# A recurrent mixer with attention and experts on eight cores: one projection, four product blocks and one set of transposes change places

### Which function is being tuned?

```python
# x: (8, 1024, 128), float32
def _lru_forward(x, ...):                  # linear recurrence with complex decay lam
    u = einsum('btd,edh->ebth', x, W_in) + b_in          # u[0], u[1]: state projections
    uc = complex(gamma * u[0], gamma * u[1])
    h = associative_scan(h[t] = lam * h[t-1] + uc[t])
    out = Re(h) @ W_mid[0] - Im(h) @ W_mid[1] + biases + u[2]
    y = gelu(out @ w1_w + w1_b) @ w2_w + w2_b + out
    return layernorm(y) * ln_g + ln_b
def _ffn(x, ...):
    q, k, v = layernorm(x) @ qkv           # attention over the 8 sequences of a time step
    attn = softmax(mask(q @ k / sqrt(8))) @ v    # causal: sequence s sees 0..s; 16 heads of 8
    h = x + attn @ proj
    l2 = layernorm(h)
    gates = top2(softmax(l2 @ router))
    return h + sum_e gates[e] * (gelu(l2 @ w1[e]) @ w2[e])     # 8 experts, 128 -> 256 -> 128
x = layernorm(x + _lru_forward(x))
x = layernorm(x + _ffn(x))
```

### What was edited?

The fourth state projection gets the bank pair of half 0, and all four are issued first; the waits on `rotate_in` follow the banks. The tile of sequence 6 (7 blocks) goes from GpSimd to VectorE; of the second half GpSimd keeps sequences 4 and 5 (5 + 6 = 11 blocks). On ScalarE `evac_ln(1)` moves ahead of `normalise_x1(0)`. On TensorE the second half's transposes of xh2 and its routing move one expert later, with ScalarE's evacuation.

```diff
-        u_bank = [(bank[1][2], bank[1][3]), (bank[0][3], bank[1][3])]
+        u_bank = [(bank[1][2], bank[1][3]), (bank[0][2], bank[0][3])]
...
-        POOL_S = [(0, 1), (4, 5, 6)]
-        DVE_S = [(2, 3), (7,)]
+        POOL_S = [(0, 1), (4, 5)]
+        DVE_S = [(2, 3), (7, 6)]
...
             scores_sums(1, 0)
+            scores_sums(1, 1)
             scores_pool_sum(1, 0)
+            residual(0)
             scores_pool_sum(1, 1)
-            residual(0)
-            scores_pool_sum(1, 2)
             scores_shift(1)
...
             normalise_xh(1)
+            evac_ln(1)
             normalise_x1(0)
-            evac_ln(1)
             exp_scores(0)
...
             normalise_xh2(1)
+            gelu_expert(0, 6)
             evac_l2(1)
-            gelu_expert(0, 6)
             gelu_expert(0, 7)
...
             def project_in(q, part):
-                if part and q:
-                    pe.wait_ge(rot_done, q)
...
             def mix_skip(q):
-                pe.wait_ge(rot_done, 1)
+                pe.wait_ge(rot_done, 2 - q)
...
             def mlp_in(q):
-                pe.wait_ge(rot_done, 2)
+                pe.wait_ge(rot_done, 2 - q)
...
             project_in(1, 0)
+            project_in(1, 1)
             pe.wait_ge(ident_ready, 1)
...
-                if j == 4:
-                    project_in(1, 1)
...
-            experts(0, 4, 5)
+            experts(0, 4, 6)
             transpose_xh2(1)
-            experts(0, 5, 6)
+            experts(0, 6, 7)
             route(1)
-            experts(0, 6, NE)
+            experts(0, 7, NE)
```

### Where does the old version spend its time?

One profiled execution on the slowest core, in us unless ns is written; L12 is line 12 of the kernel. 1 busy time (PEld: TensorE's weight loads), 2 busy tenths in 40 slices (PEclk: granted clock), 3 DMA queues, 4 the chain that ended last, 5 costly groups with the idle time before them and its releaser, 6 DMA issues.

```text
span 153.3 us, 1835 instructions; the slowest of 8 cores (150.1 to 153.3 us)
## 1 busy us (share of the span) xinstructions
PE 120.1 (78%) x558; PEld 85.6 (56%) x558; DVE 101.8 (66%) x337; ACT 61.6 (40%) x135; POOL 58.0 (38%) x59
## 2 busy tenths in 40 slices
PE   0564999999999974737270499999999999999920
PEld 0312444444444634626150377999889889999920
DVE  2899990789989996768999779923223396003482
ACT  3015011910003148386511855556863157763300
POOL 6000006093000028280994099633755905440011
PEclk9996599999999999555555556999999999999995
DMA  4899999200000000000000000000000000200002
GB/s 69 211 309 312 336 345 325 124 0 0 0 0 4 0 0 2 0 0 0 2 0 0 0 0 4 0 0 0 2 4 0 0 2 4 68 0 0 0 0 68
DMA packets 4041, 8.41 MB, mean 55 GB/s; under 512 B 448, under 2 KB 1472, under 8 KB 3776
## 3 DMA queue, kind: packets, MB, share of 16 engines
q1 hardware_dynamic: 4032, 8.31, 17.6%
HBM read 7.78 MB, written 0.52 MB: 54 GB/s over the span
## 4 chain that ended last, share of the span: by engine, by line
PE 58%; DVE 17%; issue 9%; ACT 9%; POOL 2%; DMA 1%; POOLq 1%; DVEq 0%; ACTq 0%
PE sums L938 17%; PE rest L1040 12%; PE sums L1025 5%; PE rest L954 4%; PE sums L1026 4%; PE sums L1027 4%; DVE scores L574 3%; ACT xprev L804 2%; PE rest L991 2%; DVE prod L222 2%; PE rest L961 1%; DMA vecs<-vecs_dram 1%; DVE etmp L395 1%; DVE prod L232 1%; PE rest L978 1%
## 5 line engine op out<-in xcount | busy, mean ns | idle before, releaser
L1040 PEld LDWEIGHTS rest<-ew,xprev 128*128 128x128 f32 x240 | 29.0, 192 | 1.2
L1040 PE MATMUL rest<-ew,xprev 128*128 128x128 f32 x240 | 29.0, 275 | 0.0
L938 PE MATMUL sums<-xprev,tableT 128*128 128x512 f32 x56 | 27.3, 636 | 0.0
L288 POOL TENSOR_TENSOR rs<-var_eps,minus_half 128x4 f32<-128x4 f32 x10 | 10.1, 1011 | 43.3 <-DVE var_eps L539 43.3
L847 ACT ACTIVATE xprev<-sums 128x512 f32<-128x512 f32 x32 | 18.2, 608 | 12.2 <-PE sums L1027 11.8
L660 DVE SCALAR_TENSOR_TENSOR z<-rest,gates,z 128x128 f32<-128x128 f32 x28 | 8.0, 344 | 20.9 <-PE rest L1040 20.9
L938 PEld LDWEIGHTS sums<-xprev,tableT 128*128 128x128 f32 x56 | 11.2, 208 | 11.9 <-issue 11.9
L1025 PE MATMUL sums<-l_high,ew_low 128*128 128x512 f32 x32 | 14.9, 465 | 0.2 <-POOL l_low L320 0.2
L315 POOL TENSOR_TENSOR z<-z,post 128x512 f32<-128x512 f32 x8 | 10.1, 1269 | 10.5 <-ACT post L839 10.5
L1026 PE MATMUL sums<-l_low,ew_high 128*128 128x512 f32 x32 | 13.5, 422 | 0.0
L1027 PE MATMUL sums<-l_high,ew_high 128*128 128x512 f32 x32 | 13.4, 420 | 0.0
(11 more groups left out here) (163 smaller groups left out, 213.7 us busy)
## 6 DMA issues: line engine op xcount, KB each, us to landing
xprev<-xprev_dram SPq DMA_DIRECT2D x14, 256.0 KB, 9.2
ew<-ew_dram SPq DMA_DIRECT2D x2, 1024.0 KB, 14.8
xT<-xT_dram SPq DMA_DIRECT2D x2, 256.0 KB, 4.9
x_in<-x_dram SPq DMA_DIRECT2D x1, 512.0 KB, 10.4
out<-z SPq DMA_DIRECT2D x4, 128.0 KB, 1.8
mixw<-mixw_dram SPq DMA_DIRECT2D x1, 384.0 KB, 9.6
win<-win_dram SPq DMA_DIRECT2D x1, 192.0 KB, 8.6
attw<-attw_dram SPq DMA_DIRECT2D x1, 164.0 KB, 10.4
```

Source lines behind the costliest of these rows:

```text
L288: g.tensor_tensor(rs[:, n, half(q)], var[:, half(q)], minus_half[:], ALU.pow).then_inc(rstd_sem, 1)
L938: last = t.matmul(bank[q][part], tableT[:, j, part, :], xprev[:, q, j, :], start=(j == 0), stop=(j == NCH - 1))
L1040: last = t.matmul(moe_bank(q, e, n)[:, cols(n)], hT[:, q, e % 2, f, cols(n)], ew2[:, e, f, :], start=(f == 0), stop=(f == NF - 1))
```

### What were the times without the change?

| what | value |
|---|---|
| time, median of 3 runs (lowest to highest) | 154.29 us (153.94 to 154.3) |
| time of the profiled execution | 155.12 us |
| span of core 3, the slowest, in that execution | 153.3 us |
| spans of cores 0 to 7 | 151.9, 150.2, 151.6, 153.3, 150.1, 151.2, 152.6, 151.9 us |
| mean granted TensorE clock, cores 0 to 7 | 0.884, 0.884, 0.884, 0.854, 0.894, 0.905, 0.876, 0.883 |
| TensorE busy, core 3 | 120.1 us (78%) |
| VectorE busy, core 3 | 101.8 us (66%) |
| ScalarE busy, core 3 | 61.6 us (40%) |
| GpSimd busy, core 3 | 58.0 us (38%) |
| TensorE idle ahead of the second half's transposes of xh2 (111.44 us) | 0.55 us |

### What was expected?

TensorE was taken to bound the front and, from 89.64 us, the experts, with VectorE and ScalarE between 60 and 90 us. For the slowest core -3.5 + 2.4 - 0.55, about -1.6 us, gave 152.7 us, range 151.2 to 154.6.

### Did it help?

New time over old: 1.0124, so slower.

The changed kernel takes 156.34 us (median of 4 runs, 155.59 to 156.9) against 154.3 us (median of 4, 153.94 to 154.98): a ratio of 1.0124, 95% interval 1.0068 to 1.018. It is slower by 1.2%, clear of the noise, though by less than 2%. The profiled execution took 156.2 us; its slowest core, core 1, has a span of 154.4 us. A "median core" is the median span over the cores that remain, 24 to 56 spans for each kernel.

The account below looks back on a forecast made before the run.

Parts of the forecast that it names:

- about 1.3 us more: Second half's attention, before the first residual: VectorE's extra product (7/8 of 1.33 us) and reordered sums add about 1.3 us.
- The gates: Among the experts: the gates come about 0.5 us later against the experts, and their slack should take it.
- The late exponential: First half on ScalarE: four normalisations now precede the exponential VectorE waits for, starting near 71.65 not 70.53 us, 1.1 us lost.
- The later transposes: Among the experts: one expert later, TensorE no longer waits 0.55 us for the second half's normalised tile.
- The front: Projections and prefix products on TensorE: 3.5 us gained on slow cores, 0.9 us on those that never lost the clock.
- the 0.55 us of the end: Expert stage: the gain counted for TensorE no longer waiting for the second half's normalised tile, 0.55 us.
- The other side that I had named: Slower case: remaining idle still costs clock, late gates stall ScalarE's activations; front gives 0.9, rest costs 2.5, 155.5 us; chance 0.18.

### Why was the prediction wrong?

I forecast 152.7 us, in a range of 151.2 to 154.6, with a chance of 0.70 for faster; it became 156.34 us. The main cause is the division of the attention's products. Moving the tile of sequence 6, 7 blocks, from GpSimd to VectorE made the way from VectorE's first product of the second half to the first residual 6.82 us long, where it was 4.08 us. With that division alone put back, the median core (the median of the cores' spans) fell from 153.4 to 150.15 us and the kernel took 153.49 and 153.71 us in two executions; with that division alone put into the kernel before, the median core rose from 151.95 to 154.95 us.

**The step that failed: "about 1.3 us more" for VectorE's extra product and its sums.** It was 2.74 us more. I scaled the product by its blocks, 7/8 of 1.33 us, and its sums by theirs, and held that nothing on this path waited for GpSimd. The sums were right: 2.94 us and not 2.81. The product took 2.69 us. In these rows the products on VectorE and on GpSimd did not run at the same time. GpSimd's products of 5 and 7 blocks took 1.53 and 2.09 us before, so I estimate 1.8 us for one of 6 blocks; it took 2.78 us. VectorE's first product ended at 75.7 us, 1.1 us after GpSimd's had started at 74.62 us: for that long GpSimd's stood. Then it held VectorE up in turn. VectorE's second product started at 75.66 us, GpSimd's ended at 77.4 us, and 77.4 us plus the 1.06 us that 7 blocks cost VectorE alone (an estimate: 3 blocks took 0.56 us, 4 blocks 0.69 us, so 0.13 us for each) gives 78.5 us; it ended at 78.35 us. Two products that only shared their speed would both have become longer. But VectorE's first, which ran beside GpSimd's for 1.1 us, took 1.32 us, where by the same estimate its 8 blocks are worth 1.2. With a sum put between VectorE's two products, the second took 1.45 us and the residual came 1.1 us earlier. The Trainium skill, SBUF — State Buffer, section "SBUF: two separate sides", says that VectorE and GpSimd share a pair of ports as an exclusive lock, for the whole of an instruction, also where a VectorE instruction has two inputs in SBUF. The traces agree: the products, with two inputs, stood 1.0 to 1.6 us, and a sum, with one, took 1.22 us beside GpSimd's product and 1.22 us after it.

The trace of before showed this and I passed over it. Its core 3 has GpSimd's products of 5, 6 and 7 blocks, in three narrow windows of the timeline:

```profile
74.78 1.53 POOL L222 TENSOR_TENSOR prod<-qk 128x640 f32<-128x640 f32 x1
...
76.27 2.79 POOL L222 TENSOR_TENSOR prod<-qk 128x768 f32<-128x768 f32 x1
...
79.02 2.09 POOL L222 TENSOR_TENSOR prod<-qk 128x896 f32<-128x896 f32 x1
```

A tile that costs more than a larger one on the same engine is a tile that stood still. There it cost nothing, since the waiting was on GpSimd's side and ended before VectorE needed the tile.

**The gates: "their slack should take" the delay.** I put the delay at 0.5 us against the experts, and its size was right: from the first expert product to the gates it was 8.6 to 8.7 us on all cores, and 8.2 to 8.3 us on seven of eight before (7.4 us on core 3). The slack did not take it everywhere. On six of eight cores TensorE stood 0.2 to 0.7 us for activations that ScalarE does behind the gates; before, one core stood 0.17 us. The delay is no larger because VectorE had been held up before as well. The second half's value products on VectorE went from 2.94 us to 5.90 us, but a tiny copy of the routing no longer stands beside GpSimd's products. Core 4 before and after:

```profile
91.28 2.51 DVE L652 COPY winners<-top 128x8 f32<-128x8 f32 x1
```

```profile
96.46 0.17 DVE L652 COPY winners<-top 128x8 f32<-128x8 f32 x1
```

With the division put back TensorE stood on two of four cores, and the stretch from the first expert to the end was 0.4 us shorter. That the late gates are all of this 0.4 us is argued, not shown: with the evacuation put back and the gates as late as in the changed kernel, two of four cores stood 0.9 us and two not at all, and the stretch was 63.8 to 64.2 us on all four.

**The late exponential: right on the median core.** I had it 1.1 us later. The gap was 0.5 to 1.3 us by core, and with the evacuation alone put back it was 0.04 us and the median core 1.2 us shorter. The two times of that kernel, 156.08 and 156.49 us, show no gain.

**The later transposes: right, and taken back.** The wait of 0.55 us ahead of them was gone, as forecast. The stretch from the first expert to the end still had the same 63.7 us on the slowest cores, where I had counted 0.55 us less. Compared at the same division, the gain is there: with the old division it was 63.2 to 63.5 us on four cores where the transposes come late, and 63.6 to 64.1 us in the kernel before; with the new division 63.6 to 64.1 us in the changed kernel, and 64.0 to 64.2 us on four cores of the kernel before with the division alone.

**The front: right in its mechanism, too large in size.** I gave 3.5 us to the slowest core, since core 3 of the profiled execution had lost 2.7 us to a granted clock of 0.50 after 3.06 us of idle time. Of eight cores after, seven had the full clock over that stretch. But that execution took 155.12 us, more than the median of 154.29, and its worst core stood for all; and a core can still stand idle for over 2 us and lose some clock (2.13 us of idle time, 0.76 on the mean). With the four projections first and nothing else, the slowest core of a die gained 1.8 us, the median core 2.35 us, and one execution took 152.8 us. The Trainium skill, TensorE: Matmul & The Clock Gate, Part 1, says that the clock is gated by how busy TensorE has been recently. The traces agree with it at the ends: 0.50 just after 3.06 us without work, 1.00 after 1.14 us. Between 1.8 and 2.6 us of idle time cores went either way, and what decides there stays open.

The terms as the two profiled executions have them, as medians over the eight cores: the first half's subtraction ends 2.3 us earlier, the exponential comes 1.1 us later behind it, products and sums take 2.75 us more, and the experts take the same time, which adds up to +1.5 us. The median core rose by 1.4 us (152.0 to 153.4). From the slowest core before to the slowest after it is -2.9 + 1.3 + 2.75 + 0, and the spans differ by 1.1 us. The measured difference of the times is 156.34 - 154.3 = +2.0 us, with an interval of 1.0 to 2.8 us, in which both sums lie; the rest of the 2.0 us has no cause on record. Against my terms the division was 1.45 us worse, the front 1.2 us smaller (1.7 us on the slowest core of a die), and the 0.55 us of the end did not come. So the front too was mis-sized by over 1 us; but with the division put back the kernel is faster than before, by 1.85 us on the median core, and it is the division that turned the sign.

The other side that I had named was 155.5 us, by late gates and a clock lost all the same. The direction was that. Its causes had small parts, a wait of 0.2 to 0.7 us and one core of eight with a lost clock, and the main cause was neither.

### What carries over to other kernels?

Before work is moved between VectorE and GpSimd, add up the products with two inputs on both: here they cost their sum and not their maximum, and a reduction could be put beside them at its usual 1.22 us. One input alone is no guarantee: the copy of 128x8 elements has one, and it took 2.5 us beside GpSimd's work and 0.17 us without. Look in the trace for an instruction that costs more than a larger one of its kind; it tells of a wait that no idle time shows. And size a gain on the slowest core by many executions and all cores, for the worst core of one profile has lost more than the next one will give back.

### What did the runs show of the hardware?

- An instruction that stands still for the other engine is shown as busy. Core 1 after has VectorE busy for 8.37 us of the 8.40 us from 72.84 to 81.24 us, by the windows view, and the missing 1.6 us is inside one product.
- A copy of 128x8 elements on VectorE took 2.5 us on seven cores of before and 1.34 us on core 3, beside GpSimd's work, and 0.17 us on every core after, where it came after that work. It started at 91.28 us on core 4 before and ended at 93.79 us; GpSimd's sum ended at 93.76 us.
- Idle time of 1.8 to 2.6 us after the projections cost the clock on some cores and not on others (mean granted clock from 13 to 20 us). Before, core 7 stood 1.77 us and had 0.76. In the changed kernel core 3 stood 1.94 us and kept 1.00, core 1 stood 2.13 us and had 0.76; with the evacuation put back, core 6 stood 2.61 us and kept 1.00.
